# Attention heads as 32-row tiles of TensorE in an attention and mixture-of-experts layer

### Which function is being tuned?

```python
xn = _layernorm(x)                       # x: (32, 256, 128), so (4, 256, 128) a core
x = x + attention(xn) + moe(xn)

def attention(x):                        # 16 heads of 8 dimensions
    q = rope(x @ Wq.T + bq); k = rope(x @ Wk.T + bk); v = x @ Wv.T + bv
    scores = einsum('bqhd,bkhd->bhqk', q, k) / sqrt(8)
    return einsum('bhqk,bkhd->bqhd', softmax(scores), v) @ Wo.T + bo

def moe(tokens):                         # 32 experts of width 64, top 4, and a shared expert of 128
    hidden = silu(tokens @ gate_w.T) * (tokens @ up_w.T)
    return (hidden @ down_w.T, weighted by the router's 4 of 32) + shared expert
```

### Which lines change?

The four heads of a group sit in the four 32-row quarters of the partitions: 24 rows of the stack, one row for the maximum (row 24 of each quarter), seven spare. QM with its zeros, and the copy of them, are gone. A maxima or scores pass handles two heads of both 128-blocks at once: four matmuls of 24 or 25 rows and 256 columns, alternating between two PSUM banks, one pass every two steps. Both pairs of banks (max_banks, score_banks) are used by one pass at a time. The reduction and the exponential take 1024 elements instead of 512. The maximum is turned into max_banks. The value products of four steps are issued at once and go into misc_bank, which the transposes also use. Spill and loads have new layouts: rows of ones are written once to DRAM by two DMAs, each operand of a 512-token tile is loaded as two DMAs of 128 partitions by 4 KB, and SyncE issues each load right behind its spill, waiting for the spill in between.

```diff
-STACK = 32 * PARTS
-LMROW = STACK
+TILE = 32
+STACK = HD * PARTS
+ROWS = STACK + 1
-BACK = 8
-PVLAG = 2
+LAG = 5
+PV_STEP = LAG + 4
-WARM_STEPS = {4: 6, 8: 6}
...
-        QM = sb("QM", [P, QM_SLOTS, GH, L], F32R)
-        KS = [sb(f"KS{b}", [P, GROUPS, L], F32R) for b in range(B)]
+        QS = sb("QS", [P, NT, GROUPS, T], F32R)
+        KS = sb("KS", [P, NT, GROUPS, T], F32R)
...
+            def load_stack(i, n):
+                sp.wait_ge(spilled[2 * i + n], 16 * PARTS)
+                if i == 0 and n == 0:
+                    sp.wait_ge(ones_out, 32)
+                place, arrived = ((KS, k_in), (QS, q_in))[n]
+                for f in range(2):
+                    src = bass.AP(spill, ((i * 2 + n) * SROWS * GROUPS + 2 * f) * T, [[ROWS * GROUPS * T, GH], [GROUPS * T, TILE], [1, 2 * T]])
+                    sp.dma_start(raw(place[:, i, 2 * f:2 * f + 2, :]).rearrange("p g t -> p (g t)"), src).then_inc(arrived[i][f], 16)
...
-            sp.wait_ge(qm_clear, 1)
-            sp.dma_start(raw(QM[0:STACK, GROUPS:QM_SLOTS]), raw(QM[0:STACK, 0:GROUPS])).then_inc(qm_copied, 16)
+            set_ones()
             spill_out(0, 0)
+            load_stack(0, 0)
             spill_out(0, 1)
-            load_k(0)
-            load_q(0, range(GH))
+            load_stack(0, 1)
...
-                if s in (12, 13):
-                    spill_out(1, s - 12)
+                if s in (2, 4):
+                    spill_out(1, s // 2 - 1)
+                    load_stack(1, s // 2 - 1)
...
+            def maxima(a):
+                u, hp = divmod(a, 2)
...
+                wait(pe, mx_used, a)
+                if hp == 0:
+                    wait(pe, mt_used, u)
                 for q in range(QB):
-                    last = pe.matmul(bank_of_max(s)[:, q * L:(q + 1) * L], QM[0:STACK, u % QM_SLOTS, h, q * P:(q + 1) * P],
-                                     KS[b][0:STACK, g, :], start=True, stop=True)
+                    for e in range(2):
+                        r = head_rows(2 * hp + e, STACK)
+                        last = pe.matmul(MXP[:, e * T + q * L:e * T + (q + 1) * L], QS[r, i, g, j * L + q * P:j * L + (q + 1) * P],
+                                         KS[r, i, g, j * L:(j + 1) * L], start=True, stop=True)
...
+            def scores(a):
...
+                wait(pe, p_done, a)
+                for kb in range(QB):
+                    for e in range(2):
+                        r = head_rows(2 * hp + e, ROWS)
+                        last = pe.matmul(SCP[:, e * T + kb * L:e * T + (kb + 1) * L], KS[r, i, g, j * L + kb * P:j * L + (kb + 1) * P],
+                                         QS[r, i, g, j * L:(j + 1) * L], start=True, stop=True)
...
+            def values(u):
...
+                pe.wait_ge(p_done, 2 * u + 2)
+                for kb in range(QB):
+                    for j in range(GH):
+                        last = pe.matmul(MB[TILE * j:TILE * j + TILE, (g % 2) * L:(g % 2 + 1) * L], V[:, b * QB + kb, GH * g + j, :],
+                                         PT[:, (2 * u + j // 2) % 4, (j % 2) * T + kb * L:(j % 2) * T + (kb + 1) * L],
+                                         start=(kb == 0), stop=(kb == QB - 1))
...
             def turn_max(u):
-                pe.wait_ge(mx_used, 4 * (u + 1))
-                return pe.transpose(MB[0:GH * QB, 0:P], MX[:, u % 2].rearrange("p h q -> p (h q)"), ident)
+                pe.wait_ge(mx_used, 2 * (u + 1))
+                pe.transpose(MXP[0:GH * QB, 0:P], MX[:, u % 2].rearrange("p h q -> p (h q)"), ident).then_inc(mt_done, 1)
...
             for s in STEPS:
                 q = half(s)
-                if s in WARM_STEPS:
-                    wait(pe, misc_used, misc["max", s // 4 - 1])
-                    warm(WARM_STEPS[s])
-                if 0 <= s < ASTEPS:
-                    maxima(s)
+                if s % 4 == 3 and 0 <= s // 4 < AU:
+                    turn_max(s // 4)
                 if 0 <= q < 2 * MU:
                     (up if q % 2 else gate)(q // 2)
+                if s % 2 == 0 and 0 <= s // 2 < AP:
+                    maxima(s // 2)
```

More of the change, by code:

```diff
@@ L65 @@
 LAST_H = 2
-Y_WAIT = 7
+Y_WAIT = 8
 CHAIN = 4
@@ L77, in constants @@
     sign = np.where(np.arange(HD) < HD // 2, -1.0, 1.0).astype(np.float32)
-    dim = np.tile(np.repeat(np.arange(HD), GROUPS), GH)
+    dim = np.repeat(np.arange(HD), GROUPS * GH)
     cos = np.cos(emb).astype(np.float32).T[dim]
@@ L94, in program @@
     AU = B * GROUPS
-    ASTEPS = 4 * AU
+    AP = 2 * AU
+    ASTEPS = 2 * AP
     MU = NT * KINDS
@@ L108, in program @@
     DOWN_LAG = 3
-    last_step = ASTEPS - 1 + BACK + PVLAG + 6
+    last_step = 8 * (AU // 2 - 1) + PV_STEP + 7
     last_moe = 2 * (MU - 1 + DOWN_LAG) + 1 + PAUSE - len(FIRST_HALVES)
@@ L121, in turns_at @@
         uses += [("w", i) for i in range(NT) if W_STEPS[i] == s]
[L122 to L125, removed]
+        c, r = divmod(s - PV_STEP, 8)
+        if r == 5 and 0 <= c < AU // 2:
             uses.append(("out", c))
-        c, r = divmod(s - (8 + BACK + PVLAG) - 3, 8)
-        if c % 2 == 1 and r == 0 and 0 <= c < AU // 2:
+        if r == 6 and c % 2 == 1 and 0 <= c < AU // 2:
             uses.append(("back", c // 2))
-        c, r = divmod(s - (8 + BACK + PVLAG) - 4, 8)
-        if c % 2 == 1 and r == 0 and 0 <= c < AU // 2:
+        if r == 7 and c % 2 == 1 and 0 <= c < AU // 2:
             uses.append(("wo", c // 2))
@@ L136, in turns_at @@
         return uses
-    W_STEPS = (-1, 31)
+    W_STEPS = (-1, 32)
     LOGITS_IN = [-(-NA * (i + 1) // 3) for i in range(NT)]
@@ L159, in program @@
                 misc[use] = len(misc)
-    assert len(misc) == NT + AU + AU // 2 + 2 * B + NT - 1
+    assert len(misc) == NT + AU // 2 + 2 * B + NT - 1
     with ExitStack() as stack:
@@ L167, in sem, with ps @@
             return stack.enter_context(nc.semaphore(name))
[L169 to L175, removed]
+        def ps(name, width=T):
+            return stack.enter_context(nc.psum_tensor(name, [P, width], F32))
+        GB, UB = ps("gate_bank"), ps("up_bank")
+        MXP, SCP = ps("max_banks", 2 * T), ps("score_banks", 2 * T)
+        YB, MB = ps("y_bank"), ps("misc_bank")
+        XB, VB = (GB, UB), (YB, MB, GB)
+        QKB = (MXP[:, 0:T], MXP[:, T:2 * T], SCP[:, 0:T], SCP[:, T:2 * T])
         x_all = sb("x_all", [P, NTB, D])
@@ L194, in program @@
         shift = sb("shift", [P, NTB])
-        PT = sb("PT", [P, 4, T])
-        ropea, ropeb = (PT[:, 0, :], PT[:, 2, :]), (PT[:, 1, :], PT[:, 3, :])
+        PT = sb("PT", [P, 4, 2 * T])
+        late = PT[:, 0:2, :].rearrange("p s (k t) -> p (s k) t", k=2)
+        ropea, ropeb = (late[:, 0, :], late[:, 2, :]), (late[:, 1, :], late[:, 3, :])
         ropesum = ropea
-        late = PT
         qk1 = sb("qk1", [P, 2, T], F32R)
         qk2 = sb("qk2", [P, 2, T], F32R)
-        QM = sb("QM", [P, QM_SLOTS, GH, L], F32R)
-        KS = [sb(f"KS{b}", [P, GROUPS, L], F32R) for b in range(B)]
+        ones = sb("ones", [NT * 2 * (GH + TILE - ROWS), GROUPS * T])
+        QS = sb("QS", [P, NT, GROUPS, T], F32R)
+        KS = sb("KS", [P, NT, GROUPS, T], F32R)
         V = sb("V", [P, NTB, HEADS, 32])
@@ L237, in program @@
         wsum = sb("wsum", [P, NTB])
-        spill = nc.dram_tensor("spill", (NT, 2, GH, PARTS, HD * GROUPS, T), F32).ap()
+        SROWS = GH * ROWS + TILE - ROWS
+        spill = nc.dram_tensor("spill", (NT, 2, SROWS, GROUPS, T), F32)
         wide = nc.dram_tensor("wide", (NT, E, T), F32).ap()
@@ L246, in program @@
         moe_in = [sem(f"moe_in{c}") for c in range(3)]
-        qm_clear = sem("qm_clear")
-        qm_copied = sem("qm_copied")
+        ones_set = sem("ones_set")
+        ones_out = sem("ones_out")
         v_clear = sem("v_clear")
         v_ones = sem("v_ones")
-        ones_set = sem("ones_set")
-        k_ones = sem("k_ones")
         v_ready = sem("v_ready")
@@ L275, in program @@
         spilled = [sem(f"spilled{n}") for n in range(2 * NT)]
-        q_in = [[sem(f"q_in{b}_{h}") for h in range(GH)] for b in range(B)]
-        k_in = [sem(f"k_in{b}") for b in range(B)]
+        q_in = [[sem(f"q_in{i}_{f}") for f in range(2)] for i in range(NT)]
+        k_in = [[sem(f"k_in{i}_{f}") for f in range(2)] for i in range(NT)]
         mx_done = sem("mx_done")
         mx_used = sem("mx_used")
+        mt_done = sem("mt_done")
+        mt_used = sem("mt_used")
         m_in = [sem(f"m_in{n}") for n in range(2)]
@@ L334, in load_experts, with rows_of, set_ones @@
                 sp.dma_start(place, moe_w[:, :, a:b, :]).then_inc(moe_in[c], 16)
+            def rows_of(i, n, row, dims):
+                return bass.AP(spill, ((i * 2 + n) * SROWS + row) * GROUPS * T, dims)
+            def set_ones():
+                block = SROWS * GROUPS * T
+                sp.wait_ge(ones_set, 1)
+                m = NT * 2 * GH
```

(134 more changed lines are left out.)

6 lines of the change are left out of this document (removed).

### Where does the old version spend its time?

One profiled execution on the slowest core, in us unless ns is written; L12 is line 12 of the kernel. 1 busy time (PEld: TensorE's weight loads), 2 busy tenths in 40 slices (PEclk: granted clock), 3 DMA queues, 4 the chain that ended last, 5 costly groups with the idle time before them and its releaser, 6 DMA issues.

```text
span 209.8 us, 3991 instructions; the slowest of 8 cores (204.0 to 209.8 us)
## 1 busy us (share of the span) xinstructions
PE 169.4 (81%) x974; PEld 124.2 (59%) x974; DVE 144.4 (69%) x326; ACT 101.4 (48%) x202; POOL 116.1 (55%) x95
## 2 busy tenths in 40 slices
PE   0069991804969699978859999999999999999993
PEld 0067980703958366745637776676677667766642
DVE  3567999602497988899995566766676766772542
ACT  0056660310024636733734766566657467457561
POOL 8233493542066667853967694465566556647600
PEclk9999997665596969999988999999999999999997
DMA  3882822413793329379150304313241431421001
GB/s 99 214 320 82 245 64 99 159 64 88 170 179 86 96 100 248 125 233 195 48 138 4 101 13 105 94 32 93 64 100 54 102 76 29 103 75 27 5 0 50
DMA packets 14166, 21.90 MB, mean 104 GB/s; under 512 B 1568, under 2 KB 6944, under 8 KB 14048
## 3 DMA queue, kind: packets, MB, share of 16 engines
q1 hardware_dynamic: 13072, 20.96, 36.7%
q10 hardware_dynamic: 1072, 0.69, 1.3%
HBM read 16.19 MB, written 3.80 MB: 95 GB/s over the span
## 4 chain that ended last, share of the span: by engine, by line
PE 61%; DVE 12%; DMA 11%; issue 8%; SPq 4%; ACT 1%; POOL 1%; DVEq 0%; ACTq 0%; POOLq 0%
PE bank L450 11%; PE bank L451 10%; PE bank L452 10%; PE bank L519 10%; PE bank L548 7%; DMA spill<-qk 6%; PE bank L532 6%; SPq L340 4%; DMA x_all<-x 3%; DVE MX L984 3%; DMA QM<-spill 2%; PE bank L560 1%; DVE chain L1014 1%; PE bank L446 1%; PE bank L570 1%
## 5 line engine op out<-in xcount | busy, mean ns | idle before, releaser
L829 POOL TENSOR_TENSOR chain<-chain,WB 128x512 f32<-128x512 f32 x31 | 40.0, 1290 | 47.6 <-DVE chain L1020 38.1
L984 DVE TENSOR_REDUCE MX<-bank 128x2 f32<-128x512 f32 x64 | 43.8, 687 | 24.0 <-PE bank L519 23.6
L712 ACT ACTIVATE PT<-bank 128x512 f32<-128x512 f32 x64 | 38.1, 595 | 26.1 <-PE bank L532 26.1
L519 PE MATMUL bank<-KS,QM 96*128 96x256 f32 x128 | 30.8, 327 | 19.1 <-DVE MX L984 10.1
L519 PEld LDWEIGHTS bank<-KS,QM 96*128 96x128 f32 x128 | 24.0, 211 | 34.2 <-issue 31.0
L833 POOL TENSOR_TENSOR h<-chain,h 128x512 fp32r<-128x512 f32 x32 | 41.3, 1290 | 2.3 <-ACT h L734 2.3
L1014 DVE SCALAR_TENSOR_TENSOR chain<-chain,bank 128x512 f32<-128x512 f32 x34 | 23.2, 683 | 21.0 <-ACT chain L726 21.0
L726 ACT ACTIVATE chain<-bank 128x512 f32<-128x512 f32 x34 | 20.3, 598 | 27.6 <-PE bank L452 27.3
L450 PE MATMUL bank<-xs,wm 128*128 128x512 f32 x68 | 28.6, 421 | 4.9 <-DVE chain L1014 4.9
L451 PE MATMUL bank<-xs,wm 128*128 128x512 f32 x68 | 27.9, 410 | 0.0
L452 PE MATMUL bank<-xs,wm 128*128 128x512 f32 x68 | 27.8, 410 | 0.0
(11 more groups left out here) (111 smaller groups left out, 247.3 us busy)
## 6 DMA issues: line engine op xcount, KB each, us to landing
WB<-wide SPq DMA_DIRECT2D x32, 256.0 KB, 4.3
spill<-qk SPq DMA_DIRECT2D x12, 256.0 KB
stage<-moe_w SPq DMA_DIRECT2D x2, 1152.0 KB, 11.8
QM<-QM SPq DMA_DIRECT2D x1, 1536.0 KB, 10.8
KS<-spill SPq DMA_DIRECT2D x4, 384.0 KB, 9.3
QM<-spill SPq DMA_DIRECT2D x16, 96.0 KB
WB<-moe_w SPq DMA_DIRECT2D x1, 960.0 KB, 13.2
y<-x_all SPq DMA_DIRECT2D x4, 128.0 KB, 1.9
```

The lines of the kernel that those rows point to most:

```text
L519: last = pe.matmul(bank_of_max(s)[:, q * L:(q + 1) * L], QM[0:STACK, u % QM_SLOTS, h, q * P:(q + 1) * P], KS[b][0:STACK, g, :], start=True ...
L712: act.activation(PT[:, k % 4, :], SB[k % 2][:, :], ACT.Exp, scale=1.0 / float(np.sqrt(np.float32(HD)))).then_inc(p_done, 1)
L829: pool.tensor_tensor(chain[:, m % CHAIN, :], chain[:, m % CHAIN, :], WB[:, w % WIDE_SLOTS, r % 2, :], ALU.mult).then_inc(c_done, 1)
L984: v.tensor_reduce(MX[:, u % 2, h, :], bank_of_max(s)[:, :].rearrange("p (q c) -> p q c", q=QB), AX.X, ALU.max).then_inc(mx_used, 1)
```

### What were the times without the change?

| what | value |
|---|---|
| time, median of 3 runs | 211.75 us |
| span of the profiled execution, slowest core | 209.8 us |
| time of that same execution | given only with the three runs: 210.17, 211.75, 212.62 us |
| spans of the 8 cores | 204.0 to 209.8 us |
| TensorE busy, whole span | 169.4 us (81%) |
| VectorE, GpSimd, ScalarE busy | 144.4, 116.1, 101.4 us |
| copy of zeros QM<-QM, issue to landing | 10.8 us for 1536 KB |
| loads KS<-spill, issue to landing | 9.3 us (median) for 384 KB |
| TensorE and VectorE busy in 40 to 50 us | 1.70 and 0.45 of 10 us |
| TensorE and VectorE busy in 80 to 100 us | 17.10 and 18.70 of 20 us |
| TensorE and VectorE busy in 140 to 160 us | 19.93 and 14.04 of 20 us |
| TensorE and VectorE busy in 180 to 200 us | 20.00 and 11.22 of 20 us |

### What was predicted before the run?

Bounds: operands' way through memory up to 51 us, VectorE from 60 to 100, TensorE from 120 on. Sum: 211.75 - 8 (front) - 2 (middle) + 1 (full stretch) - 2 + 3 (tail), about 204 us, range 197 to 213.

### Did it help?

New time over old: 1.212, so slower.

The changed kernel took 256.82 us (median of four runs, 256.22 to 258.99), against 212.19 us for the kernel before in the same comparison: a ratio of 1.212, 95% interval 1.204 to 1.219. Each ratio is to executions of the kernel before taken alongside, and leaves out executions in which the cores of one die ran slower at a lower granted clock. The forecast was 204 us, with a range of 197 to 213.

What follows compares the result with a forecast made beforehand.

Steps and rivals of the forecast that it cites:

- The step that said: the copy of zeros goes, both spills land by 39 us, the first products come 6 us earlier, and the larger loads give some back: Front of the kernel: with the warming matmuls (2.6 us) also leaving, about 8 us gained.
- The term for the loads: Front: larger loads and a second wait behind a spill give some back, without a size of its own.
- The step that left out the second tile: Tail sentence of the forecast: the second spill may hold back the routing weights, 2 to 3 us lost.
- The step that said: each pass saves 0.24 us if the row tiles run side by side, 15 us in all: Full stretch, from 120 us on: row tiles side by side save 0.24 us a pass, 64 passes 15 us at most.
- The step that priced each passage at about 0.1 us, some 10 us in all: Full stretch: each passage into and out of tiled products costs about 0.1 us, some 10 us lost.
- The step that said: the turned maximum waits 0.4 us for its reduction, 16 times: Full stretch: only the down product stands between reduction and turn, about 0.4 us wait, 16 times, 6 us lost.
- The full stretch: From 120 us on, where TensorE is full: savings, passages and waits together about 1 us worse.
- The rival in the prediction: Full stretch: row tiles' weight loads don't overlap, 15 us lost, about 217 us; slower in general got 0.20.
- the front: Up to 51 us, where the operands' way through memory sets the time: about 8 us gained.
- The middle: 60 to 100 us, VectorE over 90% busy: two 0.69 us reductions become one of 1.2 us, under 2 us gained.
- The tail: End of the kernel: the attention now ends before the experts, some 2 us gained.

### Why was the prediction wrong?

**The main cause.** The kernel became 44.6 us slower (212.19 to 256.82 us). The largest part, 24 to 26 us, is that each of the eight new 512 KB loads of Q and K used about 4 of the 16 DMA engines. The source of a load has 4 heads as its slowest dimension, at a distance of 25 rows and read over 32, so that it can't be written as one dimension of 128 rows. With a megabyte of such loads under way the DMA engines were busy to 0.22 and moved 77 GB/s, and what stood behind them landed after 14.3 to 14.5 us, even the 64 KB of routing weights. With 32 rows a head, so that the source is 128 even rows, the loads of Q ran at a share of 0.74 and 233 GB/s and the kernel took 232.4 us; nearly all of the gain was there by step 13 of about 80. With 33 rows a head, which needs the 4 by 32 again without any overlap, it took 258.3 us. The page "DMA: Bandwidth & Descriptors" of the Trainium skill, in "Why a DMA increments its semaphore by 16 and not by 1", states the rule: the number of engines is the largest one up to 16 that divides the sizes of both access patterns' slowest dimension that isn't 1. By that rule 4 and 128 give 4 engines and 128 and 128 give 16; the shares of 0.22 and 0.74 and the pair of kernels agree.

**The step that said: the copy of zeros goes, both spills land by 39 us, the first products come 6 us earlier, and the larger loads give some back.** The term for the loads is what failed most: it stood in the sum at nothing, without asking how many engines each load would run on, and the access pattern that decides it stood in the diff. In the changed kernel the Q spill, queued behind the loads of K, landed at 46.8 us, no earlier than before (46.2), and the first maxima started at 57.7 us instead of 49.4. What was said of the spills and the first products fits the kernel with 32 rows a head: there both spills had landed at 38.5 us and the first maxima started at 44.3 us, 5 us earlier than before the change. That the old wait of 13.5 us was the copy's doing fits this, but no run put the copy alone back.

**The step that left out the second tile.** The change moved its spills and loads from steps 12 to 15 to steps 2 and 4, and made the first exponential wait for the spills. The prediction priced of this only that the second spill might hold back the routing weights, 2 to 3 us. In the changed kernel the wait was 26.6 us on ScalarE, and 18.1 us with the loads on 16 engines. With spills and loads back at their place and the wait gone, the kernel took 226.2 us, some 7 us less by the ratios (1.103 to 1.070). The first routing weights were held back by more than forecast, 14.54 us where the median before was 2.1, but by the loads of Q: they were issued at 48.1 us, ahead of the second tile's spill at 65.5. In the idle time the granted clock fell to 0.50 (the lower level, 1.2 GHz), and in 100 to 120 us it was still 0.66, where the kernel before had 0.91: sixteen value matmuls took 1.83 us at 112.7 us and 1.07 us later on. What the clock alone costs wasn't measured apart.

**The step that said: each pass saves 0.24 us if the row tiles run side by side, 15 us in all.** The rows bear this out. Two matmuls start together, and a pass has two such rounds. This is a pass of the changed kernel, in the timeline of TensorE, with its two rounds in narrow windows:

```profile
151.17 0.40 PE L437 MATMUL up_bank<-xs,wm 128*128 128x512 f32 x1
151.50 0.39 PE L534 MATMUL score_banks<-QS,KS 25*128 25x256 f32 x2
151.72 0.28 PE L534 MATMUL score_banks<-QS,KS 25*128 25x256 f32 x2
151.93 0.49 PE L435 MATMUL gate_bank<-xs,wm 128*128 128x512 f32 x1
152.26 0.39 PE L436 MATMUL gate_bank<-xs,wm 128*128 128x512 f32 x1
```

From one start to the next it is 0.22 and 0.21 us, which looks like twice the 0.12 us of an untiled matmul of 256 columns. But the untiled ones of the kernel before show the same 0.22 us when they are the first behind tiled work, here the value products that end at 143.0 us, and 0.12 us otherwise (the first pair of rows):

```profile
141.17 0.28 PE L519 MATMUL bank<-KS,QM 96*128 96x256 f32 x1
141.41 0.40 PE L450 MATMUL bank<-xs,wm 128*128 128x512 f32 x1
...
143.01 0.38 PE L519 MATMUL bank<-KS,QM 96*128 96x256 f32 x1
143.23 0.28 PE L519 MATMUL bank<-KS,QM 96*128 96x256 f32 x1
143.34 0.40 PE L450 MATMUL bank<-xs,wm 128*128 128x512 f32 x1
```

Between 120 and 195 us the median from such a matmul to its neighbour is 0.223 us in 16 cases behind value products and 0.121 us in 17 others. So about 0.10 us belongs to the passage and not to the row tiles. The 0.21 us of the second round hold a wait of 0.09 us for the way out, as large as the one on the way in (from 151.40, 0.23 us behind the start of the last untiled matmul, to 151.50), and 0.12 us of matmul. Two rounds of 0.12 us do the work of two untiled matmuls of 512 columns, 0.47 us.

**The step that priced each passage at about 0.1 us, some 10 us in all.** This term was mis-sized: it counted the wait on the way in and the slower first product on the way out, but each passage has both. By the rows above a passage costs 0.09 us of waiting and 0.10 us on the first product behind it, and a pass has two passages, 0.38 us. A pass so costs 0.62 us of TensorE (0.24 and 0.38) instead of 0.47, and 64 passes lose 9 to 10 us: 24 us for passages against the 15 saved. This is an estimate from the rows of single passes. The page "TensorEngine Tiling (Array Packing)" of the Trainium skill, in "Tiling Modes", says that changing the mode drains the engine; the waits of 0.09 us in this trace agree with that. With the scores pass directly behind the maxima pass of the other quarters, eight matmuls took the 0.44 us of four, so that two passes shared their rounds and their passages, and the kernel took 219.1 us instead of 232.4.

**The step that said: the turned maximum waits 0.4 us for its reduction, 16 times.** Right in mechanism and near in size: the trace of the changed kernel has 15 waits of 7.7 us in all, and with the loads on 16 engines, issuing the turn behind the up product took the kernel from 232.4 to 228.2 us, 4.2 us less. It overlaps with the 13.3 us of the passes put together.

**The full stretch** was forecast 1 us worse, and steps 13 to 65 lost 10.1 us. From the chain of waits of the changed kernel, the value products every four steps:

```profile
155.34 1.00 PE misc_bank L549 x16
164.50 1.00 PE misc_bank L549 x16
...
236.21 1.01 PE misc_bank L549 x16
```

Nine groups of four steps take 80.9 us, 8.99 us each. In the kernel before they come every two steps:

```profile
151.16 0.57 PE bank L548 x8
...
191.60 0.57 PE bank L548 x8
```

Ten pairs of steps take 40.4 us, 8.09 us for four. With both passes directly behind one another four steps took 7.75 us, less than before the change.

**The rival in the prediction** (weight loads of the row tiles don't overlap, so the pairs save nothing, passages and waits remain, 217 us) came near in its sum for the full stretch, 15 us lost, but its mechanism isn't what the trace shows. The weight loads of a pass's second round start at 151.60 us, while the first round is at work, and 0.12 us ahead of their matmuls, as with the untiled ones:

```profile
151.60 0.19 PEld L534 LDWEIGHTS score_banks<-QS,KS 25*128 25x128 f32 x2
```

The pairs do save; the passages cost twice what was allowed for. So its nearness there is in part luck, and for the front neither it nor the forecast had a price. The middle (under 2 us gained by one reduction instead of two) can't be told under the idle time. The tail, forecast to gain 2 us, gained nothing: from the values of step 65 to the end of the span it was 18.3 us before and 18.6 us after.

**The sum.** Of 44.6 us, 24.4 are the loads on four engines (256.82 to 232.44). The rest, 21.8 us against the kernel before in the comparison of that run (232.44 less 210.69), is covered by three measured parts: 7 us for the second tile's early spills and loads with the wait for them, 4.2 us for the turned maximum and 13.3 us for the separate passes. They add up to 24.5 us and overlap. The three weren't undone together, so it is argued and not shown that nothing else is left over.

### What carries over to other kernels?

Before a transfer's time is estimated by its bytes, look at the slowest dimension of both sides as the instruction carries them: a padding row that breaks 128 even rows into 4 by 32 cost 26 us here. What is queued behind a slow load pays for it too, and so does an engine that goes through its list in order and waits for one small transfer. Row tiles gain by how many quarters work at once, less about 0.2 us for each passage into and out of the tiling, so put all tiled work of a step in one place. And before the time between two starts is taken for the cost of an operation, look at the same operation in another place.

### What did the runs show of the hardware that was not expected?

- The first 256-column matmul behind a change between tiled and untiled work took about 0.22 us and the next 0.12 us, untiled (96 rows) as well as row-tiled (24 or 25 rows, with 0.09 us more for the way out). Two or four row tiles at once made no difference: four matmuls took 0.43 us and eight 0.44 us.
- The starts of row-tiled matmuls didn't follow the program: in the kernel with the passes together, scores matmuls for two idle quarters are recorded at 135.93 us, ahead of maxima matmuls for busy quarters at 136.14 us. In line with this, the order of the four matmuls in a pass made no difference (0.44 us a pass either way).
- 1 MB of loads on few engines held up what was queued behind it: a 64 KB transfer landed after 14.54 us and the second spill of Q 14.26 us after its last issue. Behind 1 MB of loads on all engines the same spill took 7.38 us.
